# A causal mask added by TensorE in the score banks, with a third probability buffer and the V product moved ahead

**Trace summary.** One profiled execution on the slowest core, in us unless ns is written; L12 is line 12 of the kernel. 1 busy time (PEld: TensorE's weight loads), 2 busy tenths in 40 slices (PEclk: granted clock), 3 DMA queues, 4 the chain that ended last, 5 costly groups with the idle time before them and its releaser, 6 DMA issues.

```text
span 1016.4 us, 19372 instructions
## 1 busy us (share of the span) xinstructions
PE 841.1 (83%) x6900; PEld 475.1 (47%) x6900; DVE 735.3 (72%) x2167; ACT 490.2 (48%) x777; POOL 330.3 (32%) x363
## 2 busy tenths in 40 slices
PE   0853788887888988786898888988889899999998
PEld 0530334432343443233344433443333588888887
DVE  6329568889867888986688888858982366666675
ACT  0460246766645676554467665556787212121111
POOL 5120134556444455543355555501121000000000
PEclk9975579999989999899799988989999999999999
DMA  5031200002330000233000112130001111111100
GB/s 177 27 103 47 73 2 22 23 23 71 92 100 11 23 22 22 63 85 107 22 2 24 41 53 74 54 95 1 3 13 43 32 43 42 41 41 41 40 22 22
DMA packets 52994, 46.82 MB, mean 46 GB/s; under 512 B 7494, under 2 KB 46249, under 8 KB 52908
## 3 DMA queue, kind: packets, MB, share of 16 engines
q1 hardware_dynamic: 51196, 43.57, 14.8%
q10 hardware_dynamic: 1712, 2.11, 0.6%
HBM read 28.61 MB, written 16.78 MB: 45 GB/s over the span
## 4 chain that ended last, share of the span: by engine, by line
PE 41%; DVE 28%; PEld 14%; ACT 6%; issue 6%; POOL 2%; DMA 1%; PEldq 0%; ACTq 0%; DVEq 0%; POOLq 0%
DVE maxj L808 9%; DVE mfull L812 9%; PEld sc L1289 8%; PE ov L1250 8%; PE mx L1059 6%; PEld mx L1306 5%; PE mx L1084 4%; PE sc L1289 3%; PE ms L1084 3%; DVE picked L972 3%; ACT probs L698 3%; PE sc L1105 3%; PE mx L1214 2%; PE ms L1059 2%; PE mx L1306 2%
## 5 line engine op out<-in xcount | busy, mean ns | idle before, releaser
L698 ACT ACTIVATE probs<-sc,escale 128x1024 f32<-128x1024 f32 x320 | 326.4, 1031 | 137.8 <-PE ov L1250 128.1
L565 POOL TENSOR_TENSOR wlook<-wlook,picked 128x512 f32 (+1 forms) x144 | 183.1, 1271 | 152.5 <-DVE picked L972 152.5
L1250 PE MATMUL ov<-probs,vaug 128*32 128x256 f32 (+1 forms) x2560 | 201.5, 389 | 13.6 <-POOL probs L552 12.1
L552 POOL TENSOR_SCALAR_AFFINE_SELECT probs<-probs 128x512 f32<-128x512 f32 x128 | 84.1, 657 | 262.4 <-PEq L1233 262.4
L808 DVE CUSTOM_DVE_ANT_0 maxj<-mx,causal 128x128 bf16<-128x128 f32 (+3 forms) x320 | 143.8, 488 | 25.1 <-PE ms L1084 18.3
L1084 PE MATMUL mx<-ks,qs 48*128 48x512 f16 (+3 forms) x483 | 122.2, 358 | 38.0 <-DVE mfull L812 21.8
L1105 PE MATMUL sc<-qs,ks 50*128 50x256 f16 (+1 forms) x1280 | 125.0, 272 | 8.1 <-ACT probs L698 6.7
L812 DVE TENSOR_REDUCE mfull<-mx 128x1 f32<-128x512 f32 x163 | 108.5, 684 | 19.9 <-PE ms L1084 16.5
L1084 PE MATMUL ms<-ks,qs 48*128 48x512 f16 (+3 forms) x285 | 89.8, 358 | 36.2 <-issue 16.1
L808 DVE CUSTOM_DVE_ANT_0 maxj<-ms,causal 128x128 bf16<-128x128 f32 (+3 forms) x192 | 87.5, 484 | 36.3 <-PE mx L1084 35.9
L1250 PEld LDWEIGHTS ov<-probs,vaug 128*32 128x32 f32 x2560 | 51.7, 110 | 94.6 <-issue 61.2
(11 more groups left out here) (160 smaller groups left out, 1326.3 us busy)
## 6 DMA issues: line engine op xcount, KB each, us to landing
parts_scratch<-parts SPq DMA_DIRECT2D x16, 512.0 KB, 3.2
qs<-parts_scratch SPq DMA_DIRECT2D x96, 64.0 KB, 2.2
ks<-parts_scratch SPq DMA_DIRECT2D x96, 64.0 KB, 2.2
xin<-in_L_attn_x_dram SPq DMA_DIRECT2D x4, 1024.0 KB, 6.1
xres<-in_L_attn_x_dram SPq DMA_DIRECT2D x32, 128.0 KB, 2.1
x_scratch<-x2t SPq DMA_DIRECT2D x32, 128.0 KB, 1.7
xin<-x_scratch SPq DMA_DIRECT2D x8, 512.0 KB, 3.9
out_dram<-x2t SPq DMA_DIRECT2D x32, 128.0 KB, 1.7
```

Of the source, the lines that this page charges most:

```text
L552: nc.gpsimd.affine_select(out=p, in_=p, compare_op=ALU.is_ge, fill=0.0, base=0, pattern=[[0, GH], [1, P]], channel_multiplier=-1).then_inc ...
L565: nc.gpsimd.tensor_tensor(w, w, picked[:, step % 2, :], ALU.add).then_inc(picked_free, 1)
L698: nc.scalar.activation(p, s, ACT.Exp, scale=escale[:, 0:1]).then_inc(exp_done, 1)
L1250: last = nc.tensor.matmul(ov[32 * h:32 * (h + 1), QC - w:QC], vaug[:, kt, g * GH + h, :], probs[:, u % 2, h % 2 * HP + h // 2, 0:w], start ...
```

**Timings so far.**

- time, median of 3 runs: 1020.35 us (1019.95 to 1021.78)
- profiled execution, its own time: 1018.17 us
- its span: 1016.4 us
- TensorE matmul / VectorE / ScalarE / GpSimd busy: 841.1 / 735.3 / 490.2 / 330.3 us
- mean granted TensorE clock: 0.929

**Reference program.**

```python
x = x + attention(layernorm(x))      # q, k, v = split(x @ w_qkv + b_qkv); q, k RMS-normed, 16 heads
scores = einsum('bhqd,bhkd->bhqk', q, k) / sqrt(16)
scores = where(tril(ones((S, S))), scores, finfo.min)
probs = softmax(scores); out = einsum('bhqk,bhkd->bhqd', probs, v)
x = x + ffn(layernorm(x))            # silu(h @ lut[gate].T) * (h @ lut[up].T), then @ lut[down].T
```

**Modification.** In diagonal units two matmuls of the identity with a tile `later` (0 where the query is not before the key, -1e38 where it is) open the accumulation in the score banks, each covering the two heads of a bank; the score matmuls then add to them. GpSimd no longer selects, and its two semaphores are gone. `probs` has three buffers in place of two, and ScalarE waits for the V product of three units back. TensorE's order in a unit becomes: wait for the exponential, scores of two units ahead, V product, one fill, jobs, remaining fills; only in the first unit of a query chunk, where `ov` must first be copied out, does the V product stay behind the jobs. The constant MASKED goes from -1e30 to -1e38.

```diff
-MASKED = -1.0e30
+MASKED = -1.0e38
+    NPROBS = 3
+        later = sb("later", [P, HP, P], BF16)
-        probs = sb("probs", [P, 2, GH, QC])
+        probs = sb("probs", [P, NPROBS, GH, QC])
...
+            nc.gpsimd.memset(later[:, :, :], 0.0).then_inc(pool_self, 1)
             pool.wait_ge(pool_self, 3)
+            nc.gpsimd.affine_select(out=later[:, :, :], in_=later[:, :, :], compare_op=ALU.is_ge, fill=MASKED, base=0,
+                                    pattern=[[0, HP], [1, P]], channel_multiplier=-1)
...
-                    if is_diag(l):
-                        pool.wait_ge(exp_diag, n(exp_diag))
-                        p = probs[:, u % 2, :, 0:P]
-                        nc.gpsimd.affine_select(out=p, in_=p, compare_op=ALU.is_ge, fill=0.0, base=0,
-                                                pattern=[[0, GH], [1, P]], channel_multiplier=-1).then_inc(masked, 1)
...
-                    if u >= 2:
-                        if (l - 2) % NU in CHUNK_END:
-                            out_chunk(u - 2)
-                        act.wait_ge(av_done, u - 1)
+                    if u >= 2 and (l - 2) % NU in CHUNK_END:
+                        out_chunk(u - 2)
+                    if u >= NPROBS:
+                        act.wait_ge(av_done, u - NPROBS + 1)
...
+                if is_diag(l):
+                    for par in range(2):
+                        nc.tensor.matmul(sc[:, u % 2, par * HP:(par + 1) * HP, 0:P], identb[:, :], later[:, :, :],
+                                         start=True, stop=False, skip_group_check=True)
                 for hh in range(HP):
                     for par in range(2):
                         rows = slice(HALF * par, HALF * par + SROWS)
                         last = nc.tensor.matmul(sc[:, u % 2, par * HP + hh, 0:w], ks[g][rows, hh, kt * P:(kt + 1) * P],
-                                                qs[g][rows, hh, q0:q0 + w], start=True, stop=True)
+                                                qs[g][rows, hh, q0:q0 + w], start=not is_diag(l), stop=True,
+                                                skip_group_check=is_diag(l))
...
-                    some_fills(1)
+                    def weighted():
+                        qc, kt = UNITS[l]
+                        w = width(l)
+                        for h in range(GH):
+                            last = nc.tensor.matmul(ov[32 * h:32 * (h + 1), QC - w:QC],
+                                                    vaug[:, kt, g * GH + h, :], probs[:, u % NPROBS, h % 2 * HP + h // 2, 0:w],
+                                                    start=kt == 0, stop=kt == 2 * qc + 1)
+                            if h == 0 and l == NU - 3:
+                                last.then_inc(stack_free, 1)
+                        last.then_inc(av_done, 1)
+
                     pe.wait_ge(exp_done, n(exp_done))
-                    if is_diag(l):
-                        pe.sem_inc(exp_diag, 1)
                     if u + 2 < total:
                         scores((u + 2) // NU, (u + 2) % NU, u + 2)
                     elif nxt:
                         scores(0, (u + 2) % NU, u + 2)
+                    first = UNITS[l][1] == 0
+                    if g == 0 and is_diag(l) and UNITS[l][1] >= EARLY_V:
+                        evacuated("V", UNITS[l][1])
+                    if not first:
+                        weighted()
+                    some_fills(1)
                     for job in jobs[u]:
                         job_part(job)
-                    some_fills(1)
-                    if g == 0 and is_diag(l) and UNITS[l][1] >= EARLY_V:
-                        evacuated("V", UNITS[l][1])
-                    if is_diag(l):
-                        pe.wait_ge(masked, n(masked))
-                    qc, kt = UNITS[l]
-                    if kt == 0 and u > 0:
-                        pe.wait_ge(oT_ready, n(oT_ready))
-                    w = width(l)
-                    for h in range(GH):
-                        last = nc.tensor.matmul(ov[32 * h:32 * (h + 1), QC - w:QC],
-                                                vaug[:, kt, g * GH + h, :], probs[:, u % 2, h % 2 * HP + h // 2, 0:w],
-                                                start=kt == 0, stop=kt == 2 * qc + 1)
-                        if h == 0 and l == NU - 3:
-                            last.then_inc(stack_free, 1)
-                    last.then_inc(av_done, 1)
+                    if first:
+                        if u > 0:
+                            pe.wait_ge(oT_ready, n(oT_ready))
+                        weighted()
                     some_fills(len(fills))
```

More of the change, by code:

```diff
@@ L319, in layer_kernel @@
         sc_ready = sem("sc_ready")
-        exp_done, exp_diag, masked = sem("exp_done"), sem("exp_diag"), sem("masked")
+        exp_done = sem("exp_done")
         av_done, oT_ready = sem("av_done"), sem("oT_ready")
@@ L508, in _ @@
             nc.gpsimd.tensor_copy(identh[:, :], ident[:, :])
-            nc.gpsimd.memset(causal[:, :], 0.0).then_inc(pool_self, 1)
+            nc.gpsimd.memset(causal[:, :], 0.0)
+            nc.gpsimd.memset(later[:, :, :], 0.0).then_inc(pool_self, 1)
             pool.wait_ge(pool_self, 3)
+            nc.gpsimd.affine_select(out=later[:, :, :], in_=later[:, :, :], compare_op=ALU.is_ge, fill=MASKED, base=0,
+                                    pattern=[[0, HP], [1, P]], channel_multiplier=-1)
             tri = causal[:, BANK - P:]
@@ L696, in body @@
                     s = sc[:, u % 2, :, 0:w]
-                    p = probs[:, u % 2, :, 0:w]
+                    p = probs[:, u % NPROBS, :, 0:w]
                     nc.scalar.activation(p, s, ACT.Exp, scale=escale[:, 0:1]).then_inc(exp_done, 1)
```

**Predicted.** The prediction took TensorE as the tightest engine in attention, in a loop with VectorE over the fill banks. Its terms, -25 - 5 + 33 - 12 - 6 = -15 us, gave 1005 us, range 982 to 1027.

**After the run.** Run time went up by 2.7%.

The changed kernel takes 1050.45 us (median of 4 runs, 1048.88 to 1054.53) against 1021.07 us of the kernel before (4 runs): ratio 1.0272, 95% interval 1.0201 to 1.0343. It is slower by about 29 us. The profiled execution took 1051.38 us, its span is 1049.6 us, its mean granted clock 0.937 against 0.929.

The account below looks back on a forecast made before the run.

Parts of the forecast that it names:

- the select: Attention, V product: removing GpSimd's select ends TensorE's wait for it, a gain of 25 us, all on the path.
- the third buffer and the earlier V product: Attention: they end most of ScalarE's 126.6 us wait for the V product; a gain of 5 us.
- the masks: 128 diagonal units: two added mask matmuls each, about 0.13 us per second step, cost TensorE 33 us.
- 12 us of that absorbed: Fill banks: mask time overlaps TensorE's 39.8 us of waits for VectorE, giving 12 us back.
- the clock: Attention: a denser TensorE lifts the granted clock, 0.90 to 0.98 in this stretch; a gain of 6 us.
- Its rival: Diagonal units: mask matmuls don't overlap, cost 272 ns each, 70 us; kernel about 1042 us; slower given 0.25.

**Why the prediction was wrong.**

It forecast 1005 us (982 to 1027), faster, by 25 us for the select, 5 us for the third buffer and the earlier V product, 33 us for the masks with 12 us of that absorbed, and 6 us from the clock. The kernel takes 1050.45 us, ratio 1.0272 (1.0201 to 1.0343).

The main cause is that the masks were added to TensorE's way and nothing was taken off it in return, and that the new order adds to it again. Step by step, from ratios to the kernel before: leaving the select out gives 2 us (0.9976), where 25 were forecast; the masks add 20 us (1.0170), where 21 were forecast; the third buffer gives at most 4 us (1.0135); the new order of TensorE's work adds 14 us (1.0272), where the forecast had no cost at all. The intervals of these ratios are 4 to 8 us either way. The masks, with the select gone and with or without the third buffer, thus make half to two thirds of the loss, and the order the rest.

**The select: the step that failed first.** In the kernel before, GpSimd zeroed the forbidden probabilities and TensorE's V product waited for it. The prediction took 25 us of TensorE's wait for GpSimd (12.1 us of idle matmuls, 36.9 us with weight loads, which stand idle partly in the same moments) as time "all on the path". With the select simply left out the ratio is 0.9976 (0.9931 to 1.0022), some 2 us and not told from nothing. TensorE's waits for VectorE at the fill banks rose from 39.8 to 51.9 us, by the very 12.1 us that the matmuls no longer waited for GpSimd, and all idle time of the matmuls in attention stayed where it was (108.0 and 106.5 us). The absorption that the prediction counted for added work applies to removed waits as well: in this loop of two engines, 84% and 80% busy, TensorE came early and waited for VectorE.

**The masks: the net about right, its parts too small.** Forecast 33 us, 12 us of it absorbed. The trace has 0.32 us from the first mask matmul to the first score (the median of 128 units; 0.26 forecast), 128 x 0.32 = 41 us, and TensorE's busy time in attention rose by 43.5 us. Absorbed at the fills were 10.5 us (their waits fell from 51.9 to 41.4 us), but 25 us over all idle time. The net, without and with masks in the old order, is 18 us between the profiled executions, 20 us from the ratios and from the fastest runs, 27 us in two runs of equal clock and 30 us between the medians. The forecast of 21 us had the mechanism right; that two parts were both too small and made up for each other is luck. Its rival, 272 ns for each mask and 70 us, did not come about; the side it stood for did, by another way.

The Trainium skill says on its page TensorEngine Tiling (Array Packing), section Key Properties, that a change of tiling mode drains TensorE. The trace agrees as far as it goes: 0.21 us of idle before the scores' weights behind full-array masks, none when the masks are cut into the scores' row halves. That kernel took 1051.46 us all the same. At the one chunk boundary looked at, the next fill waited for VectorE longer by 0.15 us; what became of the rest isn't shown.

**The order: no price at all.** The prediction took 5 us for the third buffer and the earlier V product, because ScalarE waited 126.6 us for the V product. That wait did vanish, but the third buffer ended it by itself in the old order (129.2 us with two buffers, none with three), and the time stayed (1.0170 and 1.0135). In the changed kernel ScalarE waits 69.1 us for the scores and 152 us for the projections (92.6 us before): an engine with slack only waited elsewhere.

What TensorE pays for the order came unseen. Without any mask, the new order with three buffers took 1036.68 us where the old with two took 1011.15 us at the same granted clock. The order has two moves: a unit's first fill goes behind the wait for the exponential, and the V product ahead of the jobs. The old order with masks and three buffers took 1040.16 us. The late fill by itself does no harm: with the V product of every unit put back behind the jobs and nothing else undone the kernel takes 1033.41 us, ratio 1.0081 (1.0040 to 1.0123). The early V product by itself, with the fill put back ahead of the wait, took 1047.56 us, part of that at a lower clock. Both together, the changed kernel, took 1050.45 us. So the early V product costs 18 to 23 us where the fill comes late (runs of equal clock).

There the traces show where the time goes. TensorE's matmuls are busy alike in attention (619.8 us, and 618.4 us with the V product put back) and idle 96.5 us against 78.1. Most of the difference is the fills' wait for VectorE, 32.2 us against 17.5. In the first unit of a query chunk, where the V product stays behind, the changed kernel makes a fill with scores but no V product since the fill before, and 28 such fills wait 16.8 us together; with the late V product there is none of these waits. That this crowding of fills is the cause is read from the two traces; no run took it away by itself. What the early V product costs where the fill comes first stays open: there are no such fills.

**The buffer and the clock.** The third buffer was forecast to help the scores; ratios with two and three overlap (1.0170 and 1.0135). By their profiled executions the clock rose from 0.929 to 0.937. By runs of the kernel before (1007 us at 0.941, 1026 us at 0.917) that would be worth some 6 us, as forecast, an estimate. But the kernel before alone was granted 0.908 to 0.941 in 13 runs, so that the change raised the clock isn't shown.

**What to carry to other kernels.**

Where two engines feed each other through a ring of buffers, a wait that you take off one of them can come back as another wait of the same engine: leave the operation out altogether, in one run, before you pay for moving it elsewhere. Work moved from an engine with slack to the busiest one needs a gain that has been measured, not a row of waits. And spread the work that covers a partner's latency (here the V product between two fills) before you hurry a result for an engine that isn't waited for: here the late V product was worth 18 to 23 us.

**What the runs showed of the hardware.**

The granted clock moved without any change of the kernel, and the time with it: the kernel before was granted 0.908 to 0.941 in 13 runs and took 1036.32 us at the lowest, 1007.09 us at the highest. The new order without masks took 1051.36 us at 0.913 and 1036.68 us at 0.935, and at the lower clock as long as the kernel with 256 more matmuls (1050.45 us, granted 0.935 to 0.941). Whether the missing matmuls lowered its clock isn't shown, since the ranges of unchanged kernels are as wide.

Between full-array masks and the half-array scores behind them the weight loads stood idle 0.21 us, and it was 0.32 us from mask to score; with the masks in the scores' row halves it was 0.23 us, without that idle time.
